# Attention scores on quarter-height tiles of the TensorE array, in a two-layer mixture-of-experts kernel

**Profile.** One profiled execution on the slowest core, in us unless ns is written; L12 is line 12 of the kernel. 1 busy time (PEld: TensorE's weight loads), 2 busy tenths in 40 slices (PEclk: granted clock), 3 DMA queues, 4 the chain that ended last, 5 costly groups with the idle time before them and its releaser, 6 DMA issues.

```text
span 541.2 us, 7612 instructions
## 1 busy us (share of the span) xinstructions
PE 494.7 (91%) x2782; PEld 345.1 (64%) x2782; DVE 315.8 (58%) x826; ACT 278.7 (51%) x414; POOL 136.3 (25%) x136
## 2 busy tenths in 40 slices
PE   5899799998989999999999988999999999889980
PEld 4578678886545555554897865445555554669970
DVE  4654444567778787764263577877788663402223
ACT  6734344552546566667454653556656555205640
POOL 5755622331711101200000000101111005231551
PEclk9999899999999999999999998999999999899995
DMA  8970200000700000020000000000000002540003
GB/s 323 303 234 2 78 1 0 1 1 1 307 5 0 1 2 0 1 79 0 2 1 0 1 2 1 1 0 1 0 1 2 0 1 94 249 107 4 19 18 120
DMA packets 12868, 26.57 MB, mean 49 GB/s; under 512 B 1293, under 2 KB 10120, under 8 KB 11808
## 3 DMA queue, kind: packets, MB, share of 16 engines
q1 hardware_dynamic: 11392, 22.91, 12.5%
q0 software_dynamic: 1440, 3.18, 1.9%
HBM read 22.11 MB, written 5.26 MB: 51 GB/s over the span
## 4 chain that ended last, share of the span: by engine, by line
PE 77%; DVE 10%; ACT 5%; issue 3%; DMA 3%; POOL 2%; POOLq 0%; DVEq 0%; SPq 0%; ACTq 0%
PE PS L436 13%; PE PS L468 11%; PE PS L453 10%; PE PS L690 5%; PE PS L579 5%; PE PS L613 5%; PE PS L581 5%; PE PS L580 5%; PE PS L730 3%; PE PS L721 3%; DVE mx L1153 3%; PE PS L342 3%; PE PS L421 2%; PE PS L422 1%; PE PS L443 1%
## 5 line engine op out<-in xcount | busy, mean ns | idle before, releaser
L1153 DVE TENSOR_REDUCE mx<-PS 128x1 f32<-128x512 f32 x256 | 164.6, 685 | 41.8 <-PE PS L436 39.3
L854 ACT ACTIVATE wc_late<-PS 128x1024 f32<-128x1024 f32 x128 | 123.9, 1022 | 62.2 <-PE PS L453 62.0
L436 PE MATMUL PS<-Kp,Qs 128*128 128x512 f32 x256 | 95.9, 438 | 6.9 <-DVE mx L1153 5.2
L436 PEld LDWEIGHTS PS<-Kp,Qs 128*128 128x128 f32 x256 | 44.7, 190 | 70.4 <-DVE mx L1153 40.3
L453 PE MATMUL PS<-Qm,Kp 128*128 128x512 f32 x256 | 75.2, 415 | 0.8 <-DVE Qm L1165 0.6
L468 PE MATMUL PS<-wc_late,v_c 128*16 128x512 f32 x512 | 67.3, 598 | 0.7 <-ACT wc_late L854 0.7
L1438 POOL CAST Kp<-Ks 32x512 fp32r<-32x512 f32 x40 | 24.3, 607 | 135.0 <-ACT Ks L833 133.1
L453 PEld LDWEIGHTS PS<-Qm,Kp 128*128 128x128 f32 x256 | 46.5, 190 | 18.1 <-ACT wc_late L854 3.8
L579 PE MATMUL PS<-wc_late_r 128*128 128x512 f32 x96 | 41.7, 435 | 1.1 <-POOL xT_yT_r L1400 0.6
L1052 DVE TENSOR_SCALAR work<-PS,early 128x512 f32<-128x512 f32 x32 | 22.6, 747 | 25.1 <-PE PS L581 25.1
L954 ACT ACTIVATE work<-PS,late 128x160 f32<-128x160 f32 x64 | 19.8, 396 | 32.5 <-PE PS L721 32.5
(11 more groups left out here) (244 smaller groups left out, 743.5 us busy)
## 6 DMA issues: line engine op xcount, KB each, us to landing
wa<-wa_dram SPq DMA_DIRECT2D x8, 512.0 KB, 9.0
wa<-wc_dram SPq DMA_DIRECT2D x2, 2048.0 KB, 9.8
wc_late<-wc_dram SPq DMA_DIRECT2D x2, 2048.0 KB, 11.1
wb<-wb_dram SPq DMA_DIRECT2D x1, 2048.0 KB, 15.6
sel<-sel_dram POOLq DMA_DIRECT2D x2, 1024.0 KB, 5.6
late<-late_dram SPq DMA_DIRECT2D x1, 1572.0 KB, 14.9
packed_rows<-ao SPq DMA_DIRECT2D x1, 1290.0 KB, 22.9
wb<-packed_rows SPq DMA_DIRECT2D x5, 258.0 KB, 4.3
```

The lines of the kernel that those rows point to most:

```text
L436: filled(mm(p, Qs[:, G % 3, qt * P:(qt + 1) * P], Kp[:, G % 3, j, :], start=True, stop=True), (L, "max", G, qt, j))
L854: A(E4[:, 2 * (i % 2) + jp, :, :], p, ACT.Exp, scale=float(HD[L]) ** -0.5).then_inc(taken[f"s{jp}"], 1)
L1153: V.reduce_max(mx[:, G % 2, qt, j:j + 1], p, AX.X).then_inc(taken[filled_at[key][0]], 1)
```

**Timings so far.**

- median of 3 runs: 544.99 us (544.85 to 546.87)
- span of the profiled execution, first to last instruction: 541.2 us
- TensorE matmul busy: 494.7 us, 91%
- TensorE weight loads busy: 345.1 us
- VectorE busy: 315.8 us, 58%
- ScalarE busy: 278.7 us, 51%
- mean granted TensorE clock: 0.978 of full speed

**Computes.**

```python
# first layer: H = 16 heads, KPH = 4 features, S = 512 tokens
scores = jnp.einsum('bhsk,bhtk->bhst', Q[..., :KPH], K) / math.sqrt(KPH)
attn = jax.nn.softmax(scores, axis=-1)
ao = jnp.einsum('bhst,bhtv->bhsv', attn, V)
# second layer: HD = 8
attn = jax.nn.softmax(jnp.einsum('bhid,bhjd->bhij', q, k) / jnp.sqrt(jnp.float32(HD)), axis=-1)
mod = attn * coh[..., None]          # then normalised, mixed with a field term, times v
```

**Modification.** Each of the four matmuls of the scores reads the 32 partitions of its own head instead of all 128, on the weights' side and on the streaming side, and is placed on a tile of the array of 32 rows and 128 columns, `tile_position=(32 h, 0)`. The left out rows are zeros of `Kp`. The outputs, their PSUM banks, the waits and the signals are those of before. Maxima, values and all else are as they were. No instruction is added, removed or moved on any engine; behind line 452 the line numbers of the changed kernel are one higher.

```diff
                     p = claim((L, "s", i, jp), f"s{jp}")
                     for j in range(2):
-                        last = mm(p[:, j, :], Kp[:, G % 3, 2 * jp + j, kt * P:(kt + 1) * P], Qm[:, G % 2, :],
-                                  start=True, stop=True)
+                        r = slice(SL * (2 * jp + j), SL * (2 * jp + j + 1))
+                        last = mm(p[:, j, :], Kp[r, G % 3, 2 * jp + j, kt * P:(kt + 1) * P], Qm[r, G % 2, :],
+                                  start=True, stop=True, tile_position=(r.start, 0))
                     filled(last, (L, "s", i, jp))
```

**Effect.** New time over old: 0.9888, so faster.

The changed kernel takes 538.92 us (median, 537.94 to 539.27), the kernel before 544.92 in the same comparison. The ratio is 0.9888 with a 95% interval of 0.9865 to 0.9911: 6.0 us faster, beyond what a measurement cannot tell from no change. The forecast was 538.6.

The account below looks back on a forecast made before the run. TensorE, busy 91% of the span, was taken to hold the end, with VectorE's reductions hiding much of the saving. 3.5 + 1.0 + 1.9 = 6.4 us off the 544.99 median gave 538.6 us; 8-in-10 range 533.5 to 550.

Parts of the forecast that it names:

- The block: TensorE's four score matmuls, last whole-array matmul ahead to first behind: 1.14 us before, 0.88 after, saving 0.26.
- entry: Score block, switching into tiled mode: first tile 0.32 us behind the last whole matmul's start, instead of 0.23.
- exit and exposed loads: Score block: 0.32 us on leaving tiled mode, and 0.11 us for each load not hidden behind a switch.
- the switches' price: Score block: two changes of tiling mode take 0.43 us of what the side-by-side tiles save.
- rivals 2 and 3: Score tiles: loads one behind the other, 545.3 us, chance 0.14; row tiles following one another, 560 us, chance 0.10.
- The drain to the end of each record: Mode switches on TensorE: with such a drain a block saves 0.10 us instead of 0.26, about 2.5 us in sum.
- The blocks with a waited pair: 23 score blocks whose second maximum hangs on VectorE: the wait grows from 0.27 to 0.53 us, gain 0.
- Rival 1: All 64 score blocks pass on 0.26 us: 16.6 us saved, 528.4 us; chance 0.09 with what lies towards it.
- An unwaited block: Score blocks whose maxima did not wait: 14 gain 0.25 us each, 3.5 us; 8 gain 0.12 each, 1.0 us.
- three blocks that I had counted at nothing: Among 7 unwaited score blocks where TensorE waits for VectorE or placed maxima before the next block: gain 0.
- The ends: Last 12 score blocks, ScalarE bounding: TensorE catches up on its idle time, 1.3 us and 0.6 us, 1.9 together.
- The clock: Rival 4: less matmul work per stretch halves TensorE's clock, four falls per attention cost 14.4 us, 553 us; chance 0.07.

Follow-up runs that it names:

- Run 3: Changed kernel with only the first pair of heads of each score block on row tiles, the second pair on the whole array: 551.78 us (1.0150).
- runs 1 and 2: Kernel before and changed kernel, each with VectorE's maxima over only the first 256 of 512 keys: 532.37 us and 519.06 us.
- run 9: Kernel before, with each step's job issued ahead of the pair of maxima behind the scores: 553.17 us (1.0154).
- run 4: Changed kernel with score tiles of 64 rows instead of 32, two heads sharing a tile: 545.73 us (1.0015).
- run 7: Changed kernel with the maxima too on 32-row tiles of their head: 569.90 us (1.0446).

**Why the prediction was right.**

- **The block.** 0.88 us forecast from the column tiles of the values, 0.87 measured. Before, it was 1.16 and not 1.14, so that it saves 0.29 and not 0.26. Each part holds: entry 0.32 (200.00 to 200.32), tiles 3 to 4 ns apart instead of 7, exit and exposed loads as reckoned. Run 3 tests the switches' price alone (1.33 us reckoned; the 1.00 us from tile to maximum fits it), and rivals 2 and 3 fall by the trace. The drain to the end of each record, the reading that would have left 2.5 us, did not come either: the load starts 0.33 behind the last whole matmul.
- **Who passes it on.** The blocks with a waited pair gave nothing (3.76 and 3.78 us for the step), and with VectorE's work cut the distance of the kernels rose from 6.0 to 13.3 us, and each block of a regular group passed on its whole 0.29 (runs 1 and 2). Rival 1's 16.6 us would have needed that: only there do the attentions come near it, with 16.1 us.
- **The sizes.** An unwaited block of a regular group gave 0.21, not 0.25, because the second maximum behind it now waits a little for VectorE. Against that three blocks that I had counted at nothing (steps 4, and 3 and 4 of the second attention) gave 0.3 each. Steps 22 and 23, two blocks behind other jobs, gave 0.64 together in the first attention and 0.66 in the second. Steps 0 to 25 of both saved 5.6 us before the clock, where I had 4.5; the forecast does not list its blocks one by one, so the difference cannot be closed block by block. The ends came out at 1.55 and 0.7 us, for 1.3 and 0.6, but not where the forecast looked for them: ScalarE's idle time ahead of its last pair stayed (1.81 and 0.82 us for 1.74 and 0.91). What shrank is its idle time in the steps before, so that in all it idled 4.0 us instead of 4.9 at the first end and 6.1 instead of 6.5 at the second, and, at the first end, the last scores, from whose start to the values it is 0.44 us for 1.10.
- **What I had too low.** The clock. I gave it 0.07, as a case by itself that costs 14 us. It came as a small part of the likeliest case: 3.4 us more at half clock, 0.9 us lost, in the same place as before. Row tiles are not needed for it: the run with whole-array scores and the job ahead (run 9) stood at half for 3.4 and then 6.8 us around that place. Two errors in opposite directions lie in the hit: 1.5 us too little saved (6.4 forecast, 7.9 in the attentions with the clock's 0.9 added back), and clock that I had not counted: 0.9 us there and, in the profiled execution, 2.6 outside the attentions.
- **Span and median.** The 3.8 us between them were partly luck of one execution. This moved no term, but the sum was set on a base 2 us from its own. So the profiled executions are 4.1 us apart, the medians 6.0, and the forecast's 6.4 was made from terms that came to 7.9 before the clock. That block, cover and ends are right in kind is shown; that the total came within 0.3 us of 538.6 is luck. How much of the clock's share the other executions had is open, since each kernel's trace is of one.

**What to carry to other kernels.**

A change that makes one engine faster is worth what is left after the next wait: take each block of the trace apart, note whether what stands behind it waited, and count only those that did not. In this kernel small tiles of the array paid for four 512-column matmuls side by side between two changes of mode (0.87 us for 1.16) and not for two (one pair on tiles 1.33, two rounds of two 1.09, no change in all); for three no run was made, and the same sum (0.88 against four times 0.23) gives next to nothing. And one has to look in the trace whether the granted clock holds while most of the work runs on few rows. A wait is filled by moving ready work into it, and a move that helps the regular steps has to be checked on the irregular ones before it is made everywhere.

**What the runs showed of the hardware that was not expected.**

- Matmuls of different row tiles overtake each other. With 64-row tiles in the order head 0, 1 (first tile), 2, 3 (second tile), two start at 200.25 (heads 0 and 2) and two at 200.58 (heads 1 and 3) (run 4).
- With scores and maxima on 32-row tiles the granted clock stood at half for 30.7 us while matmuls were in flight for 28.8 us of them, a share that the changed kernel had at full clock; mean clock 0.895 (run 7).
